# Last routing round, block table and two experts' matrices moved into the attention part, row loads moved to the sync engine, rows sent as two float16 halves

## The chip, the cores and the metric

The program runs on one core of one Trainium2 chip. Its engines are PE (TensorE, matmuls), DVE (VectorE), ACT (ScalarE), POOL (GpSimd) and SP (SyncE, which here only issues DMAs). The metric is the device time of one execution in microseconds (us). The kernel before took 1436.2 us, the median of 3 runs (1433.78 to 1436.82).

## The reference, cut to what matters

One decoder layer on x of 16 x 256 x 256 (4096 tokens of 256 numbers), float32: self attention with 16 heads and a position bias, cross attention to a context of 120 rows, and a mixture of 8 experts. After each of the three, a residual sum and a layer norm.

```python
x = _layernorm(x + attention(x))
x = _layernorm(x + cross_attention(context, x, mask))
# the expert part, on x_flat = x.reshape(4096, 256)
logits = x_flat @ gate_w.T                                   # 8 logits a token
probs = softmax(logits)
topk_probs, topk_idx = top_k(probs, 2)
hidden = relu(einsum('th,ehf->tef', x_flat, w1) + b1)        # 256 -> 1024 per expert
all_out = einsum('tef,efh->teh', hidden, w2) + b2            # 1024 -> 256
y = sum over the 2 chosen experts of all_out * topk_probs
out = _layernorm(x + y)
```

## The kernel before

**Two parts.** The function attention and the function experts each open a block of code with one instruction stream for each engine. At the end of a block all engines meet before any goes on, so nothing of experts starts before every stream of attention has ended.

**Attention** runs 19 steps (i = -1 to 17; the function iterations, L332) for 16 batches, as a pipeline: step i does batch i's self attention and batch i-1's cross attention, and ends batch i-2 with its layer norm. A step has eight sub-steps u. x2s is the normed batch, which enters the experts: ACT writes it (L1023), SP stores it as the start of the sums, YS (L512), and copies it by another DMA into X2R (L514). X2R holds all 4096 tokens on chip, 260 numbers each: the 256 of x2, the two chosen weights, the token's number and the first chosen expert. The weights of the 8 experts are meanwhile read, scaled and split into two float16 halves, which go to dW in DRAM (L457).

**Routing.** Each token goes to 2 experts. The class Router does this for a run of token tiles, in four rounds (ROUTES: 14, 14, 2 and 2 tiles of 128 tokens). DVE finds the maximum, the two best and their places, with a little help of ACT (exponentials) and PE (count). place (L196) leaves in posu the row at which each token stands in XS, a DRAM buffer sorted by expert, and POOL sends the rows there by indirect DMA (send_rows, L209), two for each tile of tokens. Rounds 0 to 2 run in attention, round 3 at the head of experts.

**The head of experts.** After round 3 DVE writes endi (the end of each expert's rows, L1441) and then the block table (RBi: where a block's rows start; BEi, BEf and PKi: its expert). SP loads the bias b2 as b2r (L1267) and the first expert's matrices W (L1270), waits for endi, writes eight stretches of filling rows (fill, L1281), and then loads the other seven experts (L1275). ACT waits for the table, the fills and all sends, and loads the first two blocks of rows (L1370).

**The expert loop** takes 71 blocks of 128 rows (blocks, L1241: 6 fixed steps, 10 rounds of 6, and fixed steps to the end). Of block j, in the order of each engine:

- ACT, step j: weigh(j-3) (ysc, L1399), xhalf(j+1) (xhi, L1383), the load of the rows of block j+2 into XB (L1369 reads the place into a register, L1370 issues), then two hhi (L1391).
- DVE, step j: row weights wsel and wv (L1511 to L1514), result(j-3) (yl L1520, yb L1523), HB (L1491), xlo(j+1) (L1484), hlo (L1499), HB, hlo.
- PE, step j: per f of 8, first (6 matmuls of L1320 on xhi, xlo and W, into HB) and second of block j-2 (L1330, L1331, into YP or R); between f = 3 and 4 the turn of block j+1 (two float32 transposes into XTp, L1302). It starts a step when xlo of its block is there.
- POOL, step j: the token numbers tok (L1575), and the indirect DMA that adds ysc to YS (L1584), one at a time.

Float16 halves stand for float32: x = xhi + xlo and h = hhi + hlo, and the products of two low halves are left out. Waits are on semaphores by their names: wait(act, "tok", j + 1) holds ACT until tok of block j is written.

**The end.** SP waits for all additions, loads YS again in eight pieces, and DVE, POOL and ACT do the last layer norm.

Of the kernel before, what the change touches and what calls it, by code (L numbers as in the profile page):

```python
# [37 lines left out]
TMAX = max(z - a for a, z in ROUTES)  # L38
STRIDE = T + P
# [44 lines left out]
def build(nc, ctx, ap):  # L84
# [12 lines left out]
    identb = sb("identb", [P, P], BF16)  # L97
    mhalf = sb("mhalf", [P, 4])
# [16 lines left out]
    outer = dict(ident=ident, identb=identb, mhalf=mhalf, LG=LG, X2R=X2R, SC=SC, b1c=b1c, dW=dW, XS=XS, YS=YS,  # L115
                 fill=fill, rt=rt)
    with ExitStack() as inner:
        attention(nc, inner, ap, outer, sem)
# [89 lines left out]

def send_rows(pool, sem, rt, XS, r, first, count):  # L209
# [9 lines left out]
def attention(nc, ctx, ap, outer, sem):  # L219

    ident, identb, mhalf, LG, X2R, SC, b1c, dW, XS, YS, fill, rt = (outer[n] for n in (
        "ident", "identb", "mhalf", "LG", "X2R", "SC", "b1c", "dW", "XS", "YS", "fill", "rt"))
# [6 lines left out]

    wq, wk, wv, wo = (sb(n, [P, KT, D]) for n in ("wq", "wk", "wv", "wo"))  # L230
# [41 lines left out]
    wst = [sb(f"wst{k}", [P, WC]) for k in range(2)]  # L272
    w16 = [sb(f"w16_{k}", [P, 2, WC], F16) for k in range(2)]
# [4 lines left out]
    b1t = sb("b1t", [P, NE, FT])  # L278

# [20 lines left out]


# [77 lines left out]
    router = [Router(rt, n, sem, BK[1][:, 0:2 * P], BK[1][:, 2 * P:4 * P]) for n in range(3)]  # L379
    ROUTE_EXPS = {(9, 1): 0, (B, 0): 1, (B + 1, 1): 2}  # L380
    ROUTE_COUNTS = {(9, 6): (0, "V", 10), (B, 3): (1, "Oc", B - 2), (B + 1, 3): (2, "Oc", B - 1)}
# [11 lines left out]
    def _(sp):  # L393
# [13 lines left out]
        def later_loads():  # L407
# [10 lines left out]
            for name in ("ids", "tri", "desc", "jrow"):  # L418
                sp.dma_start(rt[name][:, :], ap[name]).then_inc(sem("ld_route"), 16)
# [40 lines left out]
        def fill_rows(i):  # L460


            if not isinstance(i, int) or i != 0:
                return
            sp.wait_ge(sem("ld_fill"), 16)
            sp.dma_start(XS[NE * STRIDE:NE * STRIDE + P, :], fill[:, :]).then_inc(sem("wr_fill"), 16)
            sp.dma_start(YS[T:T + P, :], fill[:, 0:D]).then_inc(sem("wr_fill"), 16)

        def step(i, mode):
# [38 lines left out]
            if on(i):  # L508
                write_parts("ck", i)
            if on(i - 2):  # L510
# [3 lines left out]
                sp.dma_start(X2R[:, bass.ds(QT * (i - 2), QT), 0:D], x2s[:, :, :]).then_inc(sem("wr_x2"), 16)  # L514
# [10 lines left out]
        sp.wait_ge(sem("wr_x2"), 32 * B)  # L525
        sp.wait_ge(sem("wr_fill"), 32)
        for k in range(2):
            sp.wait_ge(sem(f"wr_w{k}"), 16 * NE)
# [220 lines left out]
    def _(dve):  # L749
# [5 lines left out]
        dve.wait_ge(sem("ld_const"), 16)  # L755
        dve.tensor_copy(identb[:, :], ident[:, :]).then_inc(sem("identb"), 1)
# [76 lines left out]
        def item(name, b, i):  # L833
# [3 lines left out]
            if name == "V":  # L837
                wait(dve, "ld_rows", 64) if isinstance(i, int) and i < 0 else None
                wait(dve, "ones", 3) if isinstance(i, int) and i < 0 else None
# [78 lines left out]
        def routes(u, i):  # L918
# [25 lines left out]
            elif i == B + 1:  # L944
# [7 lines left out]
                elif u == 3:  # L952
                    router[2].place(dve, chain)

# [24 lines left out]
        iterations(step, dve, chain, 8 * 3 + 8)  # L979

    @block.scalar
    def _(act):
# [30 lines left out]
        def late(c, b):  # L1013
# [4 lines left out]
            if c:  # L1018
                wait(act, "wr_x2", 32 * b)
# [5 lines left out]
            ins.then_inc(sem("x2" if c else "x1"), 1)  # L1025

# [50 lines left out]
        def step(i, mode):  # L1077
            for u in range(2 * NG):
# [10 lines left out]
                first_part(u, 1, i)  # L1089
                weights(u, i, mode)  # L1090
# [6 lines left out]
    def _(pool):  # L1097
        chain = Chain(pool, sem("pool_chain"), nc, (sem("ones"), 3))
# [3 lines left out]
        pool.memset(minus[:, QT:QT + 1], 0.0).then_inc(sem("minus"), 1)  # L1102
        pool.memset(minus[:, 0:QT], -1.0).then_inc(sem("minus"), 1)
        pool.memset(rt["ones"][:, :], 1.0).then_inc(sem("ones_r"), 1)
        widths = [n for n in range(TMAX + 1) if f"keep{n}" in rt]
        for n in widths:
# [568 lines left out]
```

## Time and profile before

The profiled execution took 1431.88 us, its span (first to last instruction) is 1430.1 us.

| stretch, us | what | PE busy | DVE busy | ACT busy | granted PE clock | DMA, GB/s |
|---|---|---|---|---|---|---|
| 0 to 843 | attention | 674.17 | 676.54 | 417.35 | 0.92 | 174 |
| 843 to 879 | end of the block, round 3, table, fills | 1.52 | 10.80 | 0.21 | 0.50 | 212 |
| 879 to 944 | first eight blocks, weights loading | 46.08 | 30.75 | 13.24 | 0.84 | 220 |
| 944 to 1377 | expert loop | 374.76 | 290.32 | 123.11 | 0.99 | 38 |
| 1377 to 1430 | last blocks, sums, last norm | 11.24 | 23.73 | 21.01 | 0.66 | 171 |

Busy is the time in which an engine executed instructions; the issuing of DMAs does not count. The granted clock is a share of full speed, 2.4 GHz; the lower of its two levels, 0.50, is 1.2 GHz. DMA is what all queues moved. A share of busy time says nothing yet of who waits for whom: that is read from timelines, where a row ends with the idle time before the instruction and what ended it.

### The profile page before, as it was taken

The page shows a single profiled execution, that of the slowest core. Times are in us where ns is not written, and L with a number is a line of the kernel's source. Part 1 is how long each engine was busy: PE and PEld are TensorE (multiplying, and loading weights), DVE is VectorE, ACT ScalarE, POOL GpSimd, SP SyncE. Part 2 cuts the span into 40 slices and gives each one's busy share as a digit, 9 for nine tenths or more (in the row PEclk, how much of TensorE's full clock was granted, in tenths as well). Part 3 has the DMA queues.
Part 4 walks back from the last instruction along what each step waited for, and adds up shares of the span by engine and source line. Part 5 has one row for each costly group of instructions (what it writes and reads, how often), then busy time and mean ns, then how long its engine had stood idle before and what let it go on. Part 6 is the DMA issues. An engine that isn't in the chain of part 4 may idle for free. (4 is left out here: it accounts for less than half of the span.)

```text
span 1430.1 us, 32810 instructions
## 1 busy us (share of the span) xinstructions
PE 1107.8 (77%) x9894; PEld 783.9 (55%) x9895; DVE 1032.1 (72%) x2469; ACT 574.9 (40%) x1026; POOL 489.2 (34%) x603
## 2 busy tenths in 40 slices
PE   3788899889888888888876332788888888888870
PEld 2456666666655555655544222566666666666650
DVE  2569999999888988998987423566666666666663
ACT  1345555555545556565654110222222322222224
POOL 2233433433344345445525621122222222222224
PEclk8789999999999999999998555999999999999995
DMA  8567686677665887898765427722222222222227
GB/s 210 106 162 168 166 207 142 155 176 173 125 120 148 218 201 170 237 244 222 191 193 174 146 99 273 268 40 37 37 37 37 43 39 37 37 37 37 41 32 242
DMA packets 152516, 194.00 MB, mean 136 GB/s; under 512 B 30508, under 2 KB 133820, under 8 KB 149195
## 3 DMA queue, kind: packets, MB, share of 16 engines
q1 hardware_dynamic: 127768, 165.21, 44.3%
q0 software_dynamic: 13296, 17.83, 7.5%
q10 hardware_dynamic: 11376, 9.98, 2.8%
q8 instruction: 42, 0.69, 0.2%
q14 instruction: 34, 0.28, 0.1%
HBM read 122.63 MB, written 66.16 MB: 132 GB/s over the span
## 5 line engine op out<-in xcount | busy, mean ns | idle before, releaser
L1320 PE MATMUL HB<-xhi,W 128*128 128x128 f16 x2272 | 296.1, 224 | 61.6 <-DVE xlo L1484 56.3
L1320 PEld LDWEIGHTS HB<-xhi,W 128*128 x2272 | 204.7, 100 | 105.2 <-issue 87.1
L1584 POOL DMA_INDIRECT d_sums<-ysc,tok x71 | 111.0, 1563 | 369.7 <-ACT ysc L1399 348.2
L1320 PE MATMUL HB<-xlo,W 128*128 128x128 f16 x1136 | 228.2, 223 | 0.0
L1049 ACT ACTIVATE PT<-SB 128x1024 f32<-128x1024 f32 x128 | 131.1, 1024 | 142.2 <-PE SB L677 140.4
L777 DVE TENSOR_REDUCE mneg<-SA 128x4 f32<-128x1024 f32 x128 | 156.5, 1223 | 43.4 <-PE SA L629 41.5
L1499 DVE SCALAR_TENSOR_TENSOR hlo<-HB,hhi 128x512 f16<-128x512 f32 x142 | 98.2, 691 | 113.5 <-ACT hhi L1391 113.5
L1391 ACT ACTIVATE hhi<-HB 128x512 f16<-128x512 f32 x142 | 84.8, 597 | 159.1 <-DVE HB L1491 106.5
L1320 PEld LDWEIGHTS HB<-xlo,W 128*128 x1136 | 113.5, 100 | 51.1 <-issue 1.9
L1399 ACT ACTIVATE ysc<-yb,wv 128x256 f32<-128x256 f32 x71 | 36.1, 508 | 192.6 <-DVE yb L1523 189.9
L1491 DVE SCALAR_TENSOR_TENSOR HB<-HB,SC,b1c 128x512 f32<-128x512 f32 x142 | 106.6, 751 | 9.3 <-PE HB L1320 5.4
L677 PE MATMUL SB<-q_stack,k_stack 111*128 111x256 bf16 x512 | 80.9, 282 | 39.1 <-DVE q_stack L802 28.1
L1331 PE MATMUL YP<-W,hhi 128*128 x288 | 109.8, 382 | 1.7 <-DVE yb L1523 1.6
L1331 PE MATMUL R<-W,hhi 128*128 x280 | 107.2, 384 | 1.0
L629 PE MATMUL SA<-k_stack,q_stack 99*128 99x256 bf16 x512 | 79.4, 278 | 27.1 <-DMA k_stack<-d_k 16.4
L1053 ACT ACTIVATE PT<-SB 120x1024 f32<-120x1024 f32 x64 | 65.1, 1017 | 80.2 <-PE SB L685 63.3
L677 PEld LDWEIGHTS SB<-q_stack,k_stack 111*128 111x128 bf16 x512 | 47.5, 100 | 62.9 <-issue 33.6
L215 POOL DMA_INDIRECT d_rows<-X2R,posu x64 | 67.1, 1048 | 31.1 <-issue 17.4
L782 DVE TENSOR_REDUCE mneg<-SA 128x8 f32<-128x960 f32 x64 | 73.6, 1151 | 5.4 <-PE SA L646 3.0
L703 PE MATMUL AV<-PT,V 128*32 128x256 f32 x1024 | 75.5, 416 | 0.9 <-DVE ao L811 0.9
L629 PEld LDWEIGHTS SA<-k_stack,q_stack 99*128 99x128 bf16 x512 | 48.7, 101 | 47.3 <-issue 18.5
L717 PE MATMUL AV<-ident,avs 128*128 128x128 f32 x256 | 54.8, 296 | 20.1 <-issue 10.2
(211 smaller groups left out, 2466.5 us busy)
## 6 DMA issues: line engine op xcount, KB each, us to landing
wst<-in_w SPq DMA_DIRECT2D x32, 1024.0 KB, 8.3
d_w<-w SPq DMA_DIRECT2D x16, 1024.0 KB
W<-d_w SPq DMA_DIRECT2D x8, 2048.0 KB
k_stack<-d_k SPq DMA_DIRECT2D x96, 128.0 KB
XB<-d_rows ACTq DMA_DIRECT2D x71, 130.0 KB
d_q<-q_part SPq DMA_DIRECT2D x16, 384.0 KB, 5.9
d_k<-k_part SPq DMA_DIRECT2D x16, 384.0 KB, 2.7
q_stack<-d_q SPq DMA_DIRECT2D x16, 384.0 KB
```

Of the source, the lines that this page charges most:

```text
L629: mm = pe.matmul(SA[:, j, t * L:(t + 1) * L], stack["q"][0:PROD + PARTS, h, t * P:(t + 1) * P], stack["k"][0:PROD + PARTS, h, :], start=Tr ...
L677: mm = pe.matmul(SB[:, j, k * L:(k + 1) * L], stack["k"][:, h, k * P:(k + 1) * P], stack["q"][:, h, :], start=True, stop=True)
L703: mm = pe.matmul(AV[32 * j:32 * j + 32, 0:L], V[:, k, h, :], PT[:, slot, j, k, :], start=(k == 0), stop=(k == QT - 1))
L777: dve.tensor_reduce(mneg[:, :, 2 * half:2 * half + 2].rearrange("p t j -> p j t"), SA[:, :, :].rearrange("p j (t n) -> p j t n", n=L), AX. ...
L782: dve.tensor_reduce(mneg[:, :, :].rearrange("p t j -> p j t"), SA[:, :, 0:4 * LC].rearrange("p a (c n) -> p a c n", n=LC), AX.X, ALU.max, ...
L1049: act.activation(PT[:, slot, 2 * half:2 * half + 2, :, :].rearrange("p j k n -> p (j k n)"), SB[:, :, :].rearrange("p j n -> p (j n)"), AC ...
L1320: mm = pe.matmul(out, w.rearrange("p e n -> p (e n)"), x[n % 2][:, k, :], start=(k == 0 and half == 0 and x is xhi), stop=(k == KT - 1 and ...
L1331: mm = pe.matmul(YP[n % 2][:, :], hhi[n % 3][:, f, :], w, start=(f == 0), stop=(f == FT - 1))
L1391: act.activation(hhi[n % 3][:, 4 * c:4 * c + 4, :].rearrange("p f n -> p (f n)"), HB[n % 2][:, c, :], ACT.Relu).then_inc(sem("hhi"), 1)
L1491: dve.scalar_tensor_tensor(bank, bank, SC[:, 3:4], b1c[:, bass.ds(e, 1), 4 * c:4 * c + 4].rearrange("p e f -> p (e f)") .unsqueeze(2).to_b ...
L1499: dve.scalar_tensor_tensor(hlo[n % 3][:, 4 * c:4 * c + 4, :].rearrange("p f n -> p (f n)"), HB[n % 2][:, c, :], 0.0, hhi[n % 3][:, 4 * c:4 ...
L1584: pool.indirect_dma_start(YS, bass.IndirectOffsetOnAxis(ap=tok[n % 6][:, 0:1], axis=0), ysc[n % 2][:, :], None, compute_op=ALU.add).then_i ...
```

## The change

- Round 3 becomes a round of attention, in its last step (ROUTE_EXPS and ROUTE_COUNTS get an entry for it), and the block table becomes a function that DVE runs at the end of attention. The fills go to the end of attention on SP.
- The matrices of the first two experts are loaded in attention's last step into W, which now lies where attention's buffers wst and w16 lie; SP waits for the last of dW first. All loads of W are in two halves of 1 MB.
- XS gets its rows as two float16 halves in place of float32: ACT writes the high half into X2R (high), POOL the low half. The DMA from x2s to X2R goes; sends wait for x2lo instead.
- In the loop PE transposes float16, four tiles in place of two; ACT copies all four (xh), and DVE's xlo goes.
- SP loads the rows of all blocks; the first six have buffers of their own (XH).
- Constants of the routing are loaded and set in steps 1 and 2 instead of at the start.

The diff, cut to this (block_table holds the lines of the old table, unchanged):

```diff
@@ build
+    outer["W"] = nc.alloc_sbuf_tensor_at("W", [P, NE, 2, 2, WC], F16, offset=nc.sbuf_base)
@@ send_rows
-        pool.wait_ge(sem("wr_x2"), 32 * (t // QT + 1))
+        pool.wait_ge(sem("x2lo"), t // QT + 1)
@@ attention
+    def half_rows(b, half):
+        return X2R[:, bass.ds(QT * b, QT), :].bitcast(F16)[:, :, half * D:(half + 1) * D]
-    ROUTE_EXPS = {(9, 1): 0, (B, 0): 1, (B + 1, 1): 2}
+    ROUTE_EXPS = {(9, 1): 0, (B, 0): 1, (B + 1, 1): 2, (B + 1, 7): 3}
@@ attention, sync
+        def first_experts():
+
+            for k in range(2):
+                sp.wait_ge(sem(f"wr_w{k}"), 16 * NE)
+            for e in range(2):
+                if e:
+                    sp.wait_ge(sem("ld_W"), 32 * e)
+                for k in range(2):
+                    sp.dma_start(W[:, e, k].rearrange("p c n -> p (c n)"), dW[e, :, k].rearrange("p c n -> p (c n)")
+                                 ).then_inc(sem("ld_W"), 16)
+            if isinstance(i, int) and i == B + 1:
+                first_experts()
-                sp.dma_start(X2R[:, bass.ds(QT * (i - 2), QT), 0:D], x2s[:, :, :]).then_inc(sem("wr_x2"), 16)
+        sp.wait_ge(sem("table"), 1)
+        for e in range(NE):
+            end = sp.value_load(rt["endi"][0:1, e:e + 1], min_val=0, max_val=NE * STRIDE)
+            sp.dma_start(XS[bass.ds(end, P), :], fill[:, :]).then_inc(sem("wr_fill"), 16)
@@ attention, vector
+                elif u == 7:
+                    router[3].centre(dve, chain)
+                    router[3].shares(dve, chain)
...
+                    router[3].place(dve, chain)
+        block_table(dve, chain, sem, rt, cmp[:, :, :])
@@ attention, scalar
+        def high(b):
+
+            if not on(b):
+                return
+            wait(act, "x2", b + 1)
+            act.activation(half_rows(b, 0), x2s[:, :, :], ACT.Copy).then_inc(sem("x2hi"), 1)
+                if u == 6:
+                    high(i - 2)
@@ attention, gpsimd
+            if on(i - 2):
+                wait(pool, "x2hi", i - 1)
+                pool.tensor_tensor(half_rows(i - 2, 1), x2s[:, :, :], half_rows(i - 2, 0), ALU.subtract
+                                   ).then_inc(sem("x2lo"), 1)
             deviations("", i)
+        send_rows(pool, sem, rt, XS, 3, 0, 4)
@@ experts, sync
+        load_weights(2)
+        sp.wait_ge(sem("wr_fill"), 32 + 16 * NE)
+        sp.wait_ge(sem("table"), 2)
+        sp.wait_ge(sem("scatter"), 16 * 2 * NT)
+        for j in range(HEAD + 2):
+            wait(sp, "ld_XB", 16 * j)
+            load_rows(j, j)
+            if j % 2 and j // 2 + 3 < NE:
+                load_weights(j // 2 + 3)
+        load_weights(NE - 1)
+
+        def step(j, n):
+            if isinstance(j, int) and (j < HEAD or j + 2 >= NBLK):
+                return
+            wait(sp, "XT", j + 1)
+            wait(sp, "wv", j + 1)
+            wait(sp, "tok", j + 1)
+            wait(sp, "ld_XB", 16 * (j + 2))
+            load_rows(j + 2, n)
@@ experts, tensor
-            for k in range(KT):
-                mm = pe.transpose(XTp[:, k * P:(k + 1) * P], XB[n % 2][:, k * P:(k + 1) * P], ident[:, :])
+            rows = rows_of(j, n)[:, 0:D].bitcast(F16)
+            for k in range(2 * KT):
+                mm = pe.transpose(XTp[:, k * P:(k + 1) * P], rows[:, k * P:(k + 1) * P], identh[:, :])
-                wait(pe, "xlo", j + 1)
+                wait(pe, "xt", j + 1)
@@ experts, scalar
-            act.activation(xhi[n % 2][:, :, :], XTp[:, 0:D].rearrange("p (k n) -> p k n", k=KT), ACT.Copy
-                           ).then_inc(sem("xhi"), 1)
+            act.activation(xh[n % 2][:, :, :, :].rearrange("p a k n -> p (a k n)"), XTp[:, 0:2 * D], ACT.Copy
+                           ).then_inc(sem("xt"), 1)
-            if not (fixed and j + 2 >= NBLK):
-                more_rows(j, n)
@@ experts, vector
-        def xhalf(j, n):
-            wait(dve, "xhi", j + 1)
-            dve.tensor_tensor(xlo[n % 2][:, :, :], XTp[:, 0:D].rearrange("p (k n) -> p k n", k=KT),
-                              xhi[n % 2][:, :, :], ALU.subtract).then_inc(sem("xlo"), 1)
```

How the instructions stand now, at three places. ACT inside a round of the expert loop, before (TENSOR_LOAD and the ISA rows read the place of the next rows into a register; REGISTER_ALU rows are register work ahead of a wait):

```order
L1383 ACTIVATE xhi<-XTp 128x256
L1235 REGISTER_ALU
L1369 ISA
L1369 TENSOR_LOAD RBi
L1369 ISA x2
L1370 ISA
L1370 DMA XB<-d_rows 128x260
L1235 REGISTER_ALU
L1391 ACTIVATE hhi<-HB 128x512
L1235 REGISTER_ALU
L1391 ACTIVATE hhi<-HB 128x512
```

and of the change, the same stretch:

```order
L1469 ACTIVATE xh<-XTp 128x512
L1314 REGISTER_ALU
L1477 ACTIVATE hhi<-HB 128x512
L1314 REGISTER_ALU
L1477 ACTIVATE hhi<-HB 128x512
L1314 REGISTER_ALU
```

The register read and the row load no longer stand between the copy out of XTp and the two hhi.

SP from the end of attention into experts, before (L117 and L1265 are the end of one block and the start of the next):

```order
L512 DMA d_sums<-x2s 128x2x256
L514 DMA X2R<-x2s 128x2x256
L117 UNCONDITIONAL_BRANCH
L1265 UNCONDITIONAL_BRANCH
L1267 DMA b2r<-in_b 128x2048
L1270 DMA W<-d_w 128x8192
L1280 TENSOR_LOAD endi
L1280 ISA x2
L1281 ISA
L1281 DMA d_rows<-fill 128x260
L1280 TENSOR_LOAD endi
```

and of the change, from the start of experts (XH are buffers of rows, L1355 loads an expert's matrices in two halves):

```order
L1347 UNCONDITIONAL_BRANCH
L1349 DMA b2r<-in_b 128x2048
L1355 DMA W<-d_w 128x4096 x2
L1359 TENSOR_LOAD RBi
L1359 ISA x2
L1360 ISA
L1360 DMA XH<-d_rows 128x260
L1359 TENSOR_LOAD RBi
L1359 ISA x2
L1360 ISA
L1360 DMA XH<-d_rows 128x260
L1355 DMA W<-d_w 128x4096 x2
```

The fills are no longer in this block, and the row loads now stand on SP behind b2r and the third expert's matrices.

POOL at the end of attention, before (d_rows<-X2R are the sends; L117 is the end of the block, and the last four sends follow it):

```order
L215 DMA d_rows<-X2R,posu 33920x260 x24
L1130 TENSOR_SCALAR ve<-mv 128x2
L1131 TENSOR_TENSOR rstd<-ve,mhalf 128x2
L1133 TENSOR_TENSOR shift<-mv,rstd 128x2
L1134 TENSOR_TENSOR shift<-shift,minus 128x2
L215 DMA d_rows<-X2R,posu 33920x260 x8
L117 UNCONDITIONAL_BRANCH
L1566 UNCONDITIONAL_BRANCH
L215 DMA d_rows<-X2R,posu 33920x260 x4
```

and of the change (X2R<-x2s is the low half; L1217 to L1221 are the deviations of a norm):

```order
L259 DMA d_rows<-X2R,posu 33920x260 x24
L1261 TENSOR_TENSOR X2R<-x2s,X2R 128x2x256
L1217 TENSOR_SCALAR ve<-mv 128x2
L1218 TENSOR_TENSOR rstd<-ve,mhalf 128x2
L1220 TENSOR_TENSOR shift<-mv,rstd 128x2
L1221 TENSOR_TENSOR shift<-shift,minus 128x2
L259 DMA d_rows<-X2R,posu 33920x260 x8
L1261 TENSOR_TENSOR X2R<-x2s,X2R 128x2x256
L259 DMA d_rows<-X2R,posu 33920x260 x4
L125 UNCONDITIONAL_BRANCH
```

The last four sends now stand ahead of the block's end, behind the low half of the last batch.

## Rows read from the trace of the kernel before

**Rows 1.** busy time by stretch; columns in the first row

```profile
core 0: us, PE busy (x) PEld busy (x) DVE busy (x) ACT busy (x) POOL busy (x), PEclk, DMA share, GB/s
944.00:1377.00 433.00, 374.76 (x4132) 283.56 (x4129) 290.32 (x628) 123.11 (x250) 109.42 (x124) 0.99 0.25 38
```

**Rows 2.** timeline, DVE, loop: start, length, engine, line, operation, tiles [idle <-its end]

```profile
1089.80 0.27 DVE L1511 TENSOR_SCALAR wsel<-XB,BEf 128x1 f32<-128x1 f32 x1
...
1096.38 0.27 DVE L1511 TENSOR_SCALAR wsel<-XB,BEf 128x1 f32<-128x1 f32 x1
...
1097.57 0.48 DVE L1523 SCALAR_TENSOR_TENSOR yb<-YP,SC,yl 128x256 f32<-128x256 f32 x1
1097.97 0.75 DVE L1491 SCALAR_TENSOR_TENSOR HB<-HB,SC,b1c 128x512 f32<-128x512 f32 x1
```

**Rows 3.** timeline, ACT, the same step

```profile
1098.17 0.51 ACT L1399 ACTIVATE ysc<-yb,wv 128x256 f32<-128x256 f32 x1 [2.43 <-DVE yb L1523]
1098.58 0.36 ACT L1383 ACTIVATE xhi<-XTp 128x256 f16<-128x256 f32 x1
1099.22 0.35 ACTq L1370 DMA_DIRECT2D XB<-d_rows  x1
1099.70 0.60 ACT L1391 ACTIVATE hhi<-HB 128x512 f16<-128x512 f32 x1 [0.76 <-PE R L1331]
```

**Rows 4.** timeline, PE, first and last matmul of a step

```profile
1093.27 0.23 PE L1320 MATMUL HB<-xhi,W 128*128 128x128 f16 x1 [0.64 <-DVE xlo L1484]
...
1098.79 0.38 PE L1331 MATMUL R<-W,hhi 128*128 x1
```

**Rows 5.** timeline, PE, the ninth turn and the last

```profile
944.17 0.30 PE L1302 MATMUL XTp<-ident,XB 128*128 128x128 f32 x1
...
1373.83 0.39 PE L1302 MATMUL XTp<-ident,XB 128*128 128x128 f32 x2
```

**Rows 6.** timeline, POOL, last send of attention

```profile
847.25 0.96 POOL L215 DMA_INDIRECT d_rows<-X2R,posu  x1 [0.30 <-issue]
```

**Rows 7.** timeline, SP, head of experts (a length is that of all issues, x8)

```profile
853.42 0.35 SPq L1267 DMA_DIRECT2D b2r<-in_b  x1
...
861.17 8.54 SPq L1281 DMA_DIRECT2D d_rows<-fill  x8
869.76 51.38 SPq L1275 DMA_DIRECT2D W<-d_w  x7
```

**Rows 8.** timeline, DVE, routing and table in experts

```profile
853.54 0.17 DVE L150 TENSOR_REDUCE small<-LG 128x2 f32<-128x16 f32 x1 [10.65 <-PEq L117]
...
860.00 0.16 DVE L1441 CAST endi<-cum 128x8 int32<-128x8 f32 x1
...
867.42 0.20 DVE L1469 CAST BEi<-BEf 128x72 int32<-128x72 f32 x1
```

**Rows 9.** chain that ended last, head of experts: start, length, what

```profile
869.38 3.25 DMA d_rows<-fill
...
873.62 5.19 DMA XB<-d_rows
...
879.51 8.42 DMA XB<-d_rows
```

**Rows 10.** timeline, ACT, the last block, which issues no load

```profile
1375.97 0.51 ACT L1399 ACTIVATE ysc<-yb,wv 128x256 f32<-128x256 f32 x1 [2.35 <-DVE yb L1523]
...
1377.06 0.60 ACT L1391 ACTIVATE hhi<-HB 128x512 f16<-128x512 f32 x1 [0.32 <-DVE HB L1491]
```

**Rows 11.** busy time by stretch, b2r and the first matrices

```profile
853.40:862.00 8.60, 1.46 (x6) 1.36 (x6) 5.70 (x32) 0.21 (x1) 1.33 (x2) 0.50 0.92 360
```

**Rows 12.** timelines, ACT and POOL, sub-steps 6 and 7 of one iteration

```profile
620.28 1.02 ACT L1053 ACTIVATE PT<-SB 120x1024 f32<-120x1024 f32 x1 [1.98 <-PE SB L685]
...
622.37 0.22 POOL L1130 TENSOR_SCALAR ve<-mv 128x2 f32<-128x2 f32 x1 [4.08 <-DVE mv L865]
```

**Rows 13.** line L826 of DVE: durations in ns, minimum, median, maximum

```profile
L826 DVE TENSOR_TENSOR mr<-mneg,MTp x128: 166/167/1272, 35.3 to 802.7; 128x8 f32<-128x8 f32 x128
```

More of the change, by code:

```diff
@@ L228, in ps @@
         return ctx.enter_context(nc.psum_tensor(name, shape, dt))
+    W = outer["W"]
+    wst = [sb(f"wst{k}", [P, WC]) for k in range(2)]
+    w16 = [sb(f"w16_{k}", [P, 2, WC], F16) for k in range(2)]
     wq, wk, wv, wo = (sb(n, [P, KT, D]) for n in ("wq", "wk", "wv", "wo"))
@@ L460, in fill_rows @@
         def fill_rows(i):
+            if isinstance(i, int) and i == 1:
+                for name in ("ids", "tri", "desc", "jrow"):
+                    sp.dma_start(rt[name][:, :], ap[name]).then_inc(sem("ld_route"), 16)
             if not isinstance(i, int) or i != 0:
@@ L838, in item @@
                 wait(dve, "ld_rows", 64) if isinstance(i, int) and i < 0 else None
-                wait(dve, "ones", 3) if isinstance(i, int) and i < 0 else None
+                wait(dve, "ones", 5) if isinstance(i, int) and i < 0 else None
                 wait(dve, "AV", NG * b)
@@ L1018, in late @@
             if c:
-                wait(act, "wr_x2", 32 * b)
+                wait(act, "wr_x2", 16 * b)
+                wait(act, "x2lo", b)
             else:
@@ L1097, in _ @@
     def _(pool):
-        chain = Chain(pool, sem("pool_chain"), nc, (sem("ones"), 3))
+        chain = Chain(pool, sem("pool_chain"), nc, (sem("ones"), 5))
         pool.memset(V[:, :, :, :], 1.0).then_inc(sem("ones"), 1)
@@ L1239, in wait_apart, with rows_of @@
             apart(nc, eng, sem(name), val, (sem(held), count))
+    def rows_of(j, n):
+        return XH[j] if isinstance(j, int) and j < HEAD else XB[n % 2]
     def blocks(step, eng, chain=None, per=0, start=None):
@@ L1317, in first @@
             for k in range(KT):
-                for half, x in ((0, xhi), (0, xlo), (1, xhi)):
+                for half, x in ((0, 0), (0, 1), (1, 0)):
                     w = W[:, bass.ds(e, 1), 0, half, k * F + f * P:k * F + (f + 1) * P]
-                    mm = pe.matmul(out, w.rearrange("p e n -> p (e n)"), x[n % 2][:, k, :],
-                                   start=(k == 0 and half == 0 and x is xhi), stop=(k == KT - 1 and half == 1))
+                    mm = pe.matmul(out, w.rearrange("p e n -> p (e n)"), xh[n % 2][:, x, k, :],
+                                   start=(k == 0 and half == 0 and x == 0), stop=(k == KT - 1 and half == 1))
             if f % 4 == 3:
@@ L1538, in step @@
                 hidden(j, n, e, 0)
-            if not (fixed and j >= NBLK - 1):
-                xhalf(j + 1, n + 1)
-            if now:
                 low(j, n, 0)
```

208 lines of the change are left out of this document (90 added, 118 removed).

## The prediction

> **What bounds the kernel now.** I read the page's 40 slices first, then the busy time by stage, the timelines of the expert loop, and last the chain of waits across the switch from attention to experts. The slices show two dense stages with a hole between them, near 840 to 940 us: PE's granted clock falls there, and DMA runs at its highest rates while the engines idle. Of the two dense stages the expert loop is where the change takes most out: from 944 to 1377 us PE is busy 374.76 of 433 us, VectorE 290.32, ScalarE 123.11 [rows 1]. No engine is full, so a ring of hand-overs must set the pace.
>
> The ring is VectorE and ScalarE. One step on VectorE goes from one choice of row weights to the next, 1089.80 to 1096.38, 6.58 us [rows 2]. Where a yb ends (1097.57 + 0.48, next instruction at 1097.97), ScalarE starts ysc at 1098.17, xhi at 1098.58, then reads a register and issues a row load at 1099.22, and only at 1099.70 begins the first hhi [rows 3], for which VectorE waits before its hlo. PE works from 1093.27 to about 1099.0 (start of its last matmul 1098.79 plus some 0.2), 5.74 us of a step, after an idle of 0.64 us put down to xlo [rows 4]. So PE follows. Loop steps average (1373.83 - 944.17) / 62 = 6.93 us from the ninth block's turn to the last one's [rows 5], and I take what that lies above 6.58 to be register work at the ends of the rounds, which the change leaves.
>
> In the hole, the switch of blocks comes first: POOL's last send ends at 848.2 [rows 6], SP's first load of the expert part is at 853.42 [rows 7]. Routing starts at 853.54, gives endi at 860.00, and the block table ends at 867.6 [rows 8]; eight fills take SP from 861.17 to 869.71 [rows 7], the last lands 3.25 us after its issue, and the first row load 5.19 us after its own, at 878.81; the second takes 8.42 [rows 9], with weights passing through on the other queue. From there to the ninth turn, 944.17 [rows 5], it is 65.4 us for eight blocks.
>
> **The loop: 37 us less.** ScalarE's register read and row load leave the step, xhi (256 columns) becomes a copy of 512, and xlo leaves VectorE. A copy of 512 columns lasts as hhi does, 0.60 us; the next instruction followed ysc (0.51) after 0.41 [rows 3], so I take 0.50 from the start of the copy to the start of what follows. hhi then starts 0.41 + 0.50 = 0.91 us after ysc, where it now starts 1.53 after: 0.62 us less. The other input of hhi, VectorE's HB, is through at 1097.97 + 0.75 = 1098.72, 0.55 after ysc [rows 2, 3], so it does not decide. xlo itself gives nothing more: VectorE sat waiting for hhi behind it. What speaks for this is the last block's step, which has no row load even now: hhi starts 1.09 us after ysc, held by HB alone [rows 10]. Behind the shorter ring PE is late next: 5.74 against a step of 6.58 - 0.62 = 5.96, close but under it. The four float16 transposes I cost as the two float32 ones they replace; nothing here shows them, and PE has the 0.22 us to hide them. Of 62 steps the last two have no load now, so 60 x 0.62 = 37 us. Bounds: if the copy took as long as 0.92 from start to start, 0.2 a step or 12 us; if HB alone decided, (1.53 - 0.65) = 0.88 or 53 us.
>
> The load now stands on SP, behind waits for XT, wv, tok and the load before it; nothing else is queued there in the loop. wv, the last of them, is ready before yb starts at 1097.57 [rows 2], so SP can issue at least 1.6 us ahead of ScalarE's 1099.22 [rows 3], and I cost the new waits at nothing.
>
> **The head: 25 us less.** Routing no longer waits out the switch: VectorE's 10.65 us idle [rows 8] goes, so endi comes at 849.4, the block table ends at 857.0 and the fills at 859.1. POOL finishes its eight sends at 848.2, then makes the low half (1.2), then the last four sends at 1.26 each (0.96 and an idle of 0.30) [rows 6], by 854.5. So SP is last out. Then the switch: 5.2 us as now (848.2 to 853.42), or nothing if POOL's sends alone were the reason. I take 5.2, the only row of it: 864.3. There SP issues b2r and two 1 MB halves of the third expert, and behind them the first row. Now b2r and W, also 3 MB, moved from 853.40 to 862.00 at 360 GB/s [rows 11], so about 8.6 us, plus 0.5: first row at 873.4, against 878.81.
>
> Rows after it: read and issue 0.7, landing 3.25 as the fill did, second row at +4. A weight load takes 51.38 / 7 = 7.3 us [rows 7] and stands between rows two and three: issued at +1.5, through at +8.9, third row at +9.5. From the third turn on, compute (6.1 a step, the loop's 5.96 and a little for its value loads) is slower than the rows, which come in pairs every 9.5 us. Ninth turn: 873.4 + 9.6 + 6 x 6.1 = 919.6, against 944.17: 25 us. Bounds: no switch cost and a first row as quick as 5.19, 32 us less; every row at 8.42 and a first row late by as much, 4 us more.
>
> **The attention part: 3 us more.** ScalarE's copy of the high half (0.6) stands before a wait of 1.98 us for PE, POOL's subtraction (about 1.2) before a wait of 4.08 us for VectorE's mv [rows 12]: hidden, and paid once each of 16 iterations if that cover went (10 and 19 us). SP loses 16 DMAs of 256 KB; the constants that move are not waited for at the start. What remains is VectorE. Its subtraction of two small tiles takes 0.167 us in the median and 1.272 at most [rows 13]: now and then it stands still while POOL works, which is 0 to 18.6 us for 16 new POOL instructions of 1.16. The median says most pass; I take one in six, 3 us.
>
> The Trainium skill (SBUF — State Buffer, "SBUF: two separate sides") says that GpSimd and VectorE share one port pair as an exclusive lock, held for the whole instruction, so the loser blocks fully. The range of that row agrees with it. By the rule alone each low half could stop VectorE for its full length, and the sum would be 15 us worse.
>
> **Sum.** The profiled execution took 1431.9 us (span 1430.1): 1431.9 - 37 - 25 + 3 = 1373. The median of the three runs, 1436.2, lies 4.3 us above it, so 1377.
>
> **Rivals.**
> - PE takes over. The idle of 0.64 us before PE's step may be the hand-over itself, not the wait for xlo. Then a step cannot go below 5.74 + 0.64 = 6.38: 0.20 a step, 12 us, and 1402. For it: PE has little slack left. Against: at the round's end that idle ended with xlo too, so a later input moves it. Chance 0.20.
> - The head gains nothing: rows and weights now share SP's queue and every second row stands behind 2 MB. At 8.42 us a row the ninth turn stays near 944, and the time is 1402. For: even from a queue of their own rows took 8.42. Against: with no weights ahead of it each second row should pass. Chance 0.13.
> - The port lock costs its full price: 1393. Against: the median of 0.167. Chance 0.05.
> - Slower: in the loop, SP's loads land late. Each is issued some 1.6 us earlier than now. If its path through SP took that lead back, and each then landed in 8.42 us where the first took 5.19 [rows 9], every turn would be 3.2 us late on a ring that is no shorter: 60 x 3.2 = 192 more, 1436 + 192 - 25 + 3, about 1606. It decides where a load comes later than the 1.6 us it has won and whatever slack it has now. Against: the weights are through by then, and DMA is busy 0.25 in the loop [rows 1]. Chance 0.04.
>
> **How the numbers follow.** The forecast has 0.58, with a range of its own from 1364 to 1393 (loop 28 to 45, head 18 to 30). The range to 1403 takes in the two cases at 1402 and the lock; 1360 at the low end leaves room for a cheap switch and a ring bound by HB. A measurement here tells about 0.2%, 3 us, from no change. All cases but the last stay over 30 us below: faster 0.95, the last one 0.04 slower, and 0.01 for a mixture that ends near zero.
>
> **What would show it.** In the loop: hhi about 0.9 us after ysc, steps of 5.96, PE idle near 0.2. At the switch: endi near 849.4, first row near 873, ninth turn near 920. In the attention part: x2s of each batch no later than now by more than 0.2 us an iteration. The forecast is wrong if PE waits for row loads inside the loop, if steps stay above 6.3, or if the ninth turn comes after 930.

## The result, and the profile after

The changed kernel takes 1378.4 us (median of 8 runs, 1375.3 to 1384.5), the kernel before in the same session 1436.5 us (median of 8, 1433.8 to 1439.7). The ratio is 0.960, with a 95% interval from 0.958 to 0.962. The forecast of 1377 us lies 1.4 us beside it. That is closer than its sum deserves: two terms came out almost as worked out, and the third, which was to cost 3 us, cost 14 between the two traces and some 8 by the medians, as is worked out below.

The span of the profiled execution went from 1430.1 to 1379.2 us, 50.9 less. I cut both traces at three marks that both kernels have: the last residual norm of attention (the start of the last x2s on ScalarE), the ninth turn and the last turn on TensorE. The view is busy time by stretch, first of the kernel before, from its first x2s on, then of the changed kernel; the number behind the stretch is its length.

```profile
core 0: us, PE busy (x) PEld busy (x) DVE busy (x) ACT busy (x) POOL busy (x), PEclk, DMA share, GB/s
150.93:837.73 686.80, 564.93 (x4480) 382.50 (x4478) 582.76 (x1431) 360.16 (x614) 292.91 (x353) 0.94 0.70 177
837.73:944.17 106.44, 50.71 (x481) 40.14 (x481) 41.89 (x115) 15.14 (x30) 19.54 (x24) 0.71 0.62 215
944.17:1373.83 429.66, 371.42 (x4092) 281.06 (x4093) 287.36 (x621) 122.33 (x248) 109.42 (x124) 0.99 0.25 38
```

```profile
153.43:854.26 700.83, 570.70 (x4480) 385.98 (x4478) 590.09 (x1431) 367.82 (x630) 311.42 (x374) 0.93 0.69 174
854.26:935.36 81.10, 47.00 (x497) 37.47 (x498) 39.14 (x110) 16.92 (x31) 20.22 (x24) 0.75 0.65 229
935.36:1324.11 388.75, 366.97 (x4219) 278.00 (x4218) 262.17 (x559) 129.10 (x248) 110.73 (x126) 1.00 0.28 43
```

| stretch | before | after | difference | forecast |
|---|---|---|---|---|
| start to the first x2s | 150.93 | 153.43 | +2.5 | 0 |
| first to last x2s | 686.80 | 700.83 | +14.0 | +3 |
| last x2s to the ninth turn | 106.44 | 81.10 | -25.3 | -25 |
| ninth to last turn | 429.66 | 388.75 | -40.9 | -37 |
| last turn to the end | 56.27 | 55.09 | -1.2 | 0 |
| sum | 1430.1 | 1379.2 | -50.9 | -59 |

So the profiled executions differ by 51 us where the sum said 59; the medians differ by 58. The profiled execution of before was 4.6 us below its median, that of after (1381.1 us) 2.7 above. The miss in the sum and this offset nearly cancelled. Put against the medians, the loop and the head as measured leave 40.9 + 25.3 - 58.1 = 8 us for the attention part. That is an estimate, as each length comes from one execution.

**The loop.** VectorE's rows of one step, from one wsel to the next, and ScalarE's of the same step (start, length, engine, line, operation, tiles, idle before with what ended it):

```profile
1028.39 0.26 DVE L1548 TENSOR_SCALAR wsel<-XB,BEf 128x1 f32<-128x1 f32 x1
...
1034.33 0.27 DVE L1548 TENSOR_SCALAR wsel<-XB,BEf 128x1 f32<-128x1 f32 x1
```

```profile
1030.19 0.51 ACT L1485 ACTIVATE ysc<-yb,wv 128x256 f32<-128x256 f32 x1 [2.44 <-DVE yb L1560]
1030.60 0.58 ACT L1469 ACTIVATE xh<-XTp 128x512 f16<-128x512 f16 x1
1031.08 0.59 ACT L1477 ACTIVATE hhi<-HB 128x512 f16<-128x512 f32 x1
```

The step is 5.94 us where it was 6.58 [rows 2]. It is one of the shortest of a round; a whole round of six steps, from turn to turn, went from 41.7 to 37.5. hhi starts 0.89 after ysc, where it was 1.53 with the register read and the row load between them [rows 3]. The copy of both halves lasts 0.58, the copy of 256 columns lasted 0.36.

**The head.** SP and VectorE at the switch, and TensorE's first, third, ninth and last turn:

```profile
867.44 8.73 SPq L591 DMA_DIRECT2D d_rows<-fill  x8
877.80 0.35 SPq L1349 DMA_DIRECT2D b2r<-in_b  x1
878.21 0.90 SPq L1355 DMA_DIRECT2D W<-d_w  x2
879.94 9.21 SPq L1360 DMA_DIRECT2D XH<-d_rows  x2
...
929.56 13.24 SPq L1360 DMA_DIRECT2D XB<-d_rows  x3
```

```profile
866.30 0.16 DVE L224 CAST endi<-cum 128x8 int32<-128x8 f32 x1
873.48 0.20 DVE L250 CAST BEi<-BEf 128x72 int32<-128x72 f32 x1
```

```profile
888.22 0.59 PE L1401 MATMUL XTp<-identh,XH 128*128 128x128 f16 x4 [23.03 <-DMA XH<-d_rows]
...
897.16 0.40 PE L1401 MATMUL XTp<-identh,XH 128*128 128x128 f16 x4 [0.17 <-DMA XH<-d_rows]
...
935.36 0.38 PE L1401 MATMUL XTp<-identh,XB 128*128 128x128 f16 x4
...
1324.11 0.39 PE L1401 MATMUL XTp<-identh,XB 128*128 128x128 f16 x4
```

Counted from the last x2s, so that the late attention part drops out: endi comes at +12.0, the first turn at +34.0 (it was 878.94 - 837.73 = +41.2), the ninth at +81.1. The wait of 10.65 us that VectorE had at the switch [rows 8] is gone.

**The attention part.** The first steady batches follow each other 43.3 us apart before the change (x2s at 194.11, 237.45, 280.79, 324.09) and 44.3 after (196.60, 240.96, 285.30, 329.60). One row holds the microsecond. Ahead of the matmul with the gate TensorE now stands idle, which it did not in the same place before:

```profile
252.75 1.06 PE L673 MATMUL BK<-gate,x2T 128*128 128x8 f32 x8 [0.94 <-DVE r L921]
```

VectorE's r is late there, and five instructions ahead of r, 7.9 us after each of the first three of these x2s, stands the reason. GpSimd and VectorE side by side:

```profile
204.51 1.16 POOL L1261 TENSOR_TENSOR X2R<-x2s,X2R 128x512 f16<-128x512 f32 x1 [4.35 <-ACT X2R L1106]
204.53 1.43 DVE L867 COPY cq_stack<-mts 15x1024 bf16<-15x1024 bf16 x1
```

The low half starts 0.02 us ahead of VectorE's copy. The copy takes 1.43 instead of 0.42 and ends 0.29 after the low half. Over the stretch the groups by line show this copy alone as longer (count, busy time, mean ns), before and after:

```profile
L802 DVE COPY cq_stack<-mts 15x1024 bf16<-15x1024 bf16 x59 | 24.9, 422 | 1.9
```

```profile
L867 DVE COPY cq_stack<-mts 15x1024 bf16<-15x1024 bf16 x59 | 32.9, 557 | 1.9
```

Seven of the copies carry the 8.0 us; each ends 0.28 to 0.29 after a low half ends. In four of them the low half had started 0.01 to 0.08 us ahead of the copy. In the other three the copy's row starts first, while a send of rows is on GpSimd, and the low half follows that send:

```profile
625.56 1.37 POOL L259 DMA_INDIRECT d_rows<-X2R,posu  x1 [0.30 <-issue]
626.77 1.64 DVE L867 COPY cq_stack<-mts 15x1024 bf16<-15x1024 bf16 x1
626.96 1.16 POOL L1261 TENSOR_TENSOR X2R<-x2s,X2R 128x512 f16<-128x512 f32 x1
```

The send alone does not stop the copy: before the change the copy at 572.23 lies wholly within a send (571.36, 1.42 long) and takes 0.42. No other line of VectorE that is 2 us or longer in this stretch changed its busy time by more than 0.4.

### The profile page after: what moved, and what is told of

Same layout as the page of the kernel before. It is cut to its first block and busy times, and to the rows that moved or that the text cites. A ratio compares the mean times of both kernels' runs of the same rounds, so it can differ in the third digit from the quotient of the medians.

```text
span 1379.2 us, 33011 instructions
## 1 busy us (share of the span) xinstructions
PE 1106.0 (80%) x10036; PEld 781.6 (57%) x10037; DVE 1010.9 (73%) x2399; ACT 591.3 (43%) x1041; POOL 509.1 (37%) x619
## 5 line engine op out<-in xcount | busy, mean ns | idle before, releaser
L1419 PE MATMUL HB<-xh,W 128*128 128x128 f16 x3408 | 292.1, 221 | 25.1 <-DVE hlo L1536 11.0
L1419 PEld LDWEIGHTS HB<-xh,W 128*128 x3408 | 239.5, 98 | 119.0 <-issue 51.5
L693 PE MATMUL SA<-k_stack,q_stack 99*128 99x256 bf16 x512 | 82.7, 287 | 29.1 <-DMA k_stack<-d_k 19.6
L693 PEld LDWEIGHTS SA<-k_stack,q_stack 99*128 99x128 bf16 x512 | 49.8, 104 | 49.9 <-issue 21.9
L1429 PE MATMUL YP<-W,hlo 128*128 x252 | 68.7, 273 | 0.0
L1429 PE MATMUL R<-W,hlo 128*128 x245 | 66.8, 273 | 0.0
```

The costliest lines, as they stand in the source:

```text
L693: mm = pe.matmul(SA[:, j, t * L:(t + 1) * L], stack["q"][0:PROD + PARTS, h, t * P:(t + 1) * P], stack["k"][0:PROD + PARTS, h, :], start=Tr ...
L1419: mm = pe.matmul(out, w.rearrange("p e n -> p (e n)"), xh[n % 2][:, x, k, :], start=(k == 0 and half == 0 and x == 0), stop=(k == KT - 1 a ...
L1429: pe.matmul(YP[n % 2][:, 0:D], hlo[n % 3][:, f, :], w[:, 0:D], start=False, stop=False)
```

## The experiments

The theories at the start: the attention part loses its time to that copy (A there), or to something else that the change put in, such as ScalarE's high copy in the chain to the next x2s, or the moved constants. For the loop: the place of the row load was worth the gain, or the halves were. For the head: which of its parts held. Eight kernels ran. In the table all lengths are read from each kernel's own trace, as in the result. The edits are shown shortened: `...` and comments stand for lines left out, and conditions for the first and last blocks, semaphore increments and full slices are not shown.

| kernel | first to last x2s | last x2s to first turn | to ninth turn | ninth to last turn | median, us | ratio to before, 95% |
|---|---|---|---|---|---|---|
| before | 686.8 | 41.2 | 106.4 | 429.7 | 1436.5 | 1 |
| after | 700.8 | 34.0 | 81.1 | 388.8 | 1378.4 | 0.960 (0.958 to 0.962) |
| low half held | 686.1 | 33.6 | 80.7 | 388.8 | 1368.4 | 0.954 (0.950 to 0.959) |
| two rows first | 704.1 | 26.7 | 84.1 | 390.8 | 1385.7 | 0.966 (0.962 to 0.970) |
| loads on ScalarE | 692.8 | 33.4 | 80.5 | 428.4 | 1414.8 | 0.988 (0.982 to 0.994) |
| xh early | 705.8 | 33.4 | 82.1 | 386.3 | 1373.5 | 0.955 (0.950 to 0.960) |
| low half on VectorE | 690.6 | 34.2 | 82.2 | 389.0 | 1368.7 | 0.954 (0.949 to 0.958) |
| held, and xh early | 692.0 | 33.5 | 80.9 | 386.4 | 1364.4 | 0.951 (0.948 to 0.954) |
| no matrices ahead | 699.2 | 33.8 | 96.7 | 390.0 | 1389.6 | 0.967 (0.963 to 0.971) |
| fills split | 704.1 | 34.2 | 81.8 | 389.4 | 1373.3 | 0.957 (0.953 to 0.960) |

The ratios are to runs of the kernel before in the same session (medians 1436.5 for the changed kernel; 1434.1 for the held low half, two rows first, loads on ScalarE and xh early; 1436.6 for the other four). Medians of four to eight runs whose extremes lie 8 to 16 us apart: differences of 3 us between two of them say nothing, and the columns of the trace are what is read.

The first column needs care, as each length is of one execution. Six kernels have GpSimd make the low half as in the changed kernel (after, two rows first, loads on ScalarE, xh early, no matrices ahead, fills split), and yet they took from 692.8 to 705.8 us. Up to the tenth x2s they took 417.5 to 422.4, the kernel before 413.2, the two held ones 413.8 and 413.9, and the low half on VectorE 415.2: there the kinds stand apart. From the tenth on they overlap: 273.4 to 285.7 for the six, 273.6 before, 272.1 and 278.2 held, 275.4 on VectorE. The clock granted to TensorE in that part, 0.84 to 0.89 over the ten kernels (0.87 before, 0.85 after), does not put them in this order either.

**Low half held.** GpSimd waits for VectorE's copy before it makes the low half.

```
                 wait(pool, "x2hi", i - 1)
+                wait(pool, "auxc", NG * (i - 1) + 3) if on(i - 1) else None
                 pool.tensor_tensor(half_rows(i - 2, 1), x2s, half_rows(i - 2, 0), ALU.subtract)
```

> The changed kernel, but GpSimd starts each low half only when VectorE's copy of the cross group's maxima into cq_stack (the third of the batch before) has ended; nothing is left out. Theory A (VectorE's copy stands still for the length of a GpSimd subtraction that starts just ahead of it, 1.43 us instead of 0.42): the copy is 0.42 again, batches follow each other 43.3 us apart instead of 44.3 in the stretch from 200 to 330 us, the last x2s comes 8 to 14 us earlier than 854.26, and the time falls from 1378 to between 1364 and 1370. Theory B (the attention part is longer through ScalarE's high copy, the moved constants or the slower start): the last x2s stays within 2 us of 854 and the time within 1375 to 1381.

The same place in the same batch, GpSimd and VectorE:

```profile
200.86 0.42 DVE L867 COPY cq_stack<-mts 15x1024 bf16<-15x1024 bf16 x1
201.31 0.29 DVE L876 TENSOR_TENSOR ao<-AV,rc 128x128 f32<-128x128 f32 x1
201.42 1.16 POOL L1262 TENSOR_TENSOR X2R<-x2s,X2R 128x512 f16<-128x512 f32 x1 [4.94 <-DVE cq_stack L867]
201.52 1.15 DVE L847 TENSOR_REDUCE mneg<-SA 128x8 f32<-128x960 f32 x1
```

The low half now starts 0.6 us later after its x2s (8.49 against 7.91), beside VectorE's reduction, which keeps its 1.15 us. The copies are back to 25.0 us in all (424 ns each), the batches to 43.35 us, and the stretch from first to last x2s to 686.1, as before the change. The last x2s came 18.6 us earlier than after the change, more than A's 8 to 14: 14.8 from this stretch, the rest because this execution reached its first x2s at 149.6. A stands, by the copies and the batches. The time fell to 1368, at the late end of what A gave and 10 us below the changed kernel; the 14.8 is between two executions, and this one was 6.9 below its kernel's median.

**Low half on VectorE.** The subtraction moves to the end of VectorE's last unit of an iteration; GpSimd has none.

```
+                if u == 2 * NG - 1 and on(i - 2):
+                    wait(dve, "x2hi", i - 1)
+                    dve.tensor_tensor(half_rows(i - 2, 1), x2s, half_rows(i - 2, 0), ALU.subtract)
```

> The changed kernel, but VectorE makes the low half itself, at the end of each iteration's last unit, and GpSimd makes none; nothing is left out. Theory A (what costs in the attention part is that VectorE's copy stands still behind GpSimd's subtraction): the copies into cq_stack are 0.42 again; VectorE pays some 0.69 us an iteration instead (as its hlo of the same size), partly in its idle time, so from the first x2s to the last 686 to 697 us, against 700.8 with the low half on GpSimd and 686.1 with it held back; time 1366 to 1376. Theory B (the wait chain high copy, low half, next x2s is what costs, wherever the low half is made): first to last x2s 700 us or more, time 1378 or more.

690.6 us, 3.8 over the stretch before the change, though VectorE carries 15 subtractions of 0.68 in it. The copies take 24.8 us in all again, and the time is 1368.7, as with the low half held. ScalarE's high copy and the wait of the next x2s for the low half are as in the changed kernel, so they are not what cost the time. B falls.

**Loads on ScalarE.** The loop's row loads go back to where they were.

```
-        blocks(step, sp)               # SP's loop of row loads
...
             xhalf(j + 1, n + 1)
+            more_rows(j, n)      # waits wv, tok, ld_XB; reads the row's place; issues the load on ScalarE
             hidden(j, n)
```

> The changed kernel, but the row loads of the loop are issued by ScalarE again, behind xh and ahead of the first hhi, as before the change. Theory A (the loop's step is the ring yb, ysc, xh, hhi, hlo, and the load's place in it was worth the gain): hhi starts 1.5 to 1.65 us after ysc instead of 0.90, the step is 6.55 to 6.65 instead of 5.95, 60 steps, so 36 to 42 us slower: 1414 to 1420. Theory B (the gain came from the row halves: no xlo on VectorE, one copy on ScalarE): the step stays below 6.1 and the time below 1388.

```profile
1038.80 0.51 ACT L1483 ACTIVATE ysc<-yb,wv 128x256 f32<-128x256 f32 x1 [2.44 <-DVE yb L1560]
1039.21 0.58 ACT L1467 ACTIVATE xh<-XTp 128x512 f16<-128x512 f16 x1
1039.86 0.35 ACTq L1460 DMA_DIRECT2D XB<-d_rows  x1
1040.33 0.60 ACT L1475 ACTIVATE hhi<-HB 128x512 f16<-128x512 f32 x1 [0.54 <-issue]
```

hhi is 1.53 after ysc again, the steps (turn to turn) are 6.6 to 6.75 in four of a round's six, and the loop takes 428.4 us against 429.7 before the change. So with the halves in place the load's place is worth 39.6 us, and the halves with the load on ScalarE are worth 1.3. A stands. What SP's loads would give without the halves was not run.

**xh early.** ScalarE copies the next block's rows ahead of ysc.

```
+            xhalf(j + 1, n + 1)
             weigh(j - LAG, n - LAG)
-            xhalf(j + 1, n + 1)
             hidden(j, n)
```

> The changed kernel, but ScalarE makes the copy xh of the next block ahead of ysc instead of behind it. Theory A (the ring through ScalarE still sets the step at 5.95): hhi starts about 0.65 us after ysc, held by HB alone, and PE with its 5.72 us of matmuls is late next: step 5.72 to 5.80, 60 steps, 9 to 14 us less, 1364 to 1369. Theory B (at 5.95 PE with its hand-over is the bound already): step and time unchanged, 1376 to 1380. Theory C: the wait for the transposes holds ysc back; step above 6.0, slower.

```profile
1052.65 0.60 ACT L1469 ACTIVATE xh<-XTp 128x512 f16<-128x512 f16 x1 [2.05 <-PE XTp L1401]
1053.19 0.51 ACT L1485 ACTIVATE ysc<-yb,wv 128x256 f32<-128x256 f32 x1
1053.78 0.60 ACT L1477 ACTIVATE hhi<-HB 128x512 f16<-128x512 f32 x1
```

```profile
1054.41 0.69 DVE L1536 SCALAR_TENSOR_TENSOR hlo<-HB,hhi 128x512 f16<-128x512 f32 x1 [0.66 <-ACT hhi L1477]
1055.32 0.76 DVE L1528 SCALAR_TENSOR_TENSOR HB<-HB,SC,b1c 128x512 f32<-128x512 f32 x1 [0.22 <-PE HB L1419]
```

hhi starts 0.59 after ysc, yet the four short steps of a round stay at 5.92 to 5.98 from turn to turn. Now VectorE waits for TensorE's HB, and no TensorE row of these steps shows an idle time. B is right: at 5.95 TensorE is the bound already. What the edit gives in the loop is 2.5 us, at the rounds' ends: their two long steps are 7.18 and 6.17 where most of the changed kernel's are 7.17 and 6.50. The time, 1373.5, is 2.5 below B's range; the runs of this kernel lie 16 us apart.

**Two rows first.** The first two rows are loaded ahead of b2r and the third expert's matrices.

```
-        sp.dma_start(b2r, ...)
-        load_weights(2)
         for j in range(HEAD + 2):
             load_rows(j, j)
+            if j == 1:
+                sp.dma_start(b2r, ...)
+            if j % 2:
+                load_weights(j // 2 + 2)
+        load_weights(NE - 2)
         load_weights(NE - 1)
```

> The changed kernel, but SP issues the first two row loads of the expert part ahead of b2r and the third expert's matrices, and the later matrices each one pair of rows later. Theory A (the first row's 8.1 us from issue to landing are 3 MB that stand ahead of it): it lands 2 to 3 us after its issue, first turn 6 to 8 us earlier after the switch; the ninth turn wins at most 5 us, as all matrices still pass before it, so 1373 to 1379. Theory B (a first row takes 5 to 8 us whatever is ahead, as 5.2 before the change): first turn within 2 us of now, time 1378 or some us above.

```profile
872.88 3.21 SPq L1357 DMA_DIRECT2D XH<-d_rows  x2
...
906.51 18.19 SPq L1352 DMA_DIRECT2D W<-d_w  x6
926.08 16.28 SPq L1357 DMA_DIRECT2D XB<-d_rows  x3
```

```profile
875.13 0.58 PE L1401 MATMUL XTp<-identh,XH 128*128 128x128 f16 x4 [15.75 <-DMA XH<-d_rows]
...
932.54 0.61 PE L1401 MATMUL XTp<-identh,XB 128*128 128x128 f16 x4 [7.89 <-DMA XB<-d_rows]
```

The first turn follows its row's issue by 2.25 us and comes 7.3 us earlier after the last x2s: A. But the last three experts' matrices now stand ahead of the ninth row on SP, where it was two, and TensorE waits 7.89 us for it; the ninth turn is 3 us later than in the changed kernel, not up to 5 earlier. 7 us were won and 10 lost, and with 1385.7 the time is above A's 1379.

**No matrices ahead.** All eight experts' matrices go between the head's row loads.

```
-            if isinstance(i, int) and i == B + 1:
-                first_experts()
...
-        load_weights(2)
+        load_weights(0)
             if j % 2:
-                load_weights(j // 2 + 3)
+                load_weights(j // 2 + 1)
+        for e in range(5, NE):
+            load_weights(e)
```

> The changed kernel, but no expert's matrices are loaded in the attention part; all 8 experts' go between the row loads of the head, in the same order as now (the first expert's ahead of the first row, two more at the end of the row of loads). Theory A (the head's row loads stand in SP's one queue behind the matrices, and the ninth row's load behind all of them): first turn as now after the switch, but the load of the ninth row 12 to 15 us later, and the ninth turn 8 to 12 us later after the last x2s than 81.1; time 1386 to 1391. Theory B (the preload was worth nothing, the gain of the head is the earlier routing alone): ninth turn within 2 us of 81.1, time 1376 to 1381.

```profile
911.66 25.19 SPq L1345 DMA_DIRECT2D W<-d_w  x8
938.01 21.97 SPq L1350 DMA_DIRECT2D XB<-d_rows  x4
```

```profile
944.70 0.61 PE L1392 MATMUL XTp<-identh,XB 128*128 128x128 f16 x4 [15.73 <-DMA XB<-d_rows]
```

The first turn stays where it was, at +33.8. The ninth row's load comes 90.0 us after the last x2s instead of 75.3, and the ninth turn 15.6 later. A holds, with a price above its 8 to 12. So of the head's 25.3 us, some 15 are due to the two experts' matrices loaded early.

**Fills split.** ScalarE issues four of the eight fills.

```
-        for e in range(NE):
+        for e in range(0, NE, 2):            # SP; the odd ones on ScalarE
```

> The changed kernel, but ScalarE issues four of the eight fills, beside SP's four. Theory A (the switch waits for the last engine to be out plus about 1.6 us, and SP's fills are last now): SP is out some 4 us earlier, then VectorE's block table decides, and b2r comes 2 to 3 us earlier after the last x2s than 23.5 us; first turn as much earlier. Theory B (GpSimd's last send plus some 5.4 us sets it, as 5.2 stood before the change): b2r stays at 23.5 within 0.3 us. Time 1374 to 1379 either way.

```profile
867.67 4.10 SPq L591 DMA_DIRECT2D d_rows<-fill  x4
878.06 0.34 SPq L1354 DMA_DIRECT2D b2r<-in_b  x1
```

```profile
871.52 0.98 POOL L259 DMA_INDIRECT d_rows<-X2R,posu  x1 [0.30 <-issue]
```

SP is out at 871.77, 17.3 us after the last x2s instead of 21.9, and b2r comes 23.6 us after the last x2s, as in the changed kernel (23.5). It follows the end of GpSimd's last send, 872.50, by 5.56. In the changed kernel that is 5.53, and before the change it was 5.2 [rows 6, 7]. The end of VectorE's block table does not set it either: b2r follows that by 4.12 in the changed kernel and by 3.02 with the low half on VectorE, where it still comes 5.54 after the last send. B.

**Held, and xh early.** Both edits together.

> The changed kernel with the low half held behind VectorE's copy and with xh ahead of ysc. If the two gains are of separate places they add: some 14 us in the attention part, 2 to 3 in the loop (its steps at 5.95 either way, only the rounds' ends shorter), together 1360 to 1366 and 0.947 to 0.953 of the kernel before. If the early xh is worth nothing beyond the spread of runs: 1364 to 1369, as with the held low half alone.

1364.4 us, median of 6 runs from 1358.1 to 1366.6: below the changed kernel, and 0.951 (0.948 to 0.954) of the kernel before. The loop takes 386.4 and the copies stay at 424 ns; the gains are of separate places. From first to last x2s it took 692.0, 6 us above the held low half alone. That excess is in the last six batches (278.2 against 272.2 from the tenth x2s on), where all these kernels scatter, those with one and the same attention part by 12 us; what makes it is open.

## Why the prediction was right, and where it was wrong

**The attention term failed.** "The median says most pass; I take one in six, 3 us": this step put 3 us where the two traces show 14.0 and the medians some 8, by the sum above. Three pairs of kernels differ in the low half alone (held, on VectorE, and held beside the early xh): their medians lie 10.0, 9.7 and 9.2 us apart, their ratios to the kernel before 8, 9 and 6 us. Two errors are in it.

First, it took the wrong instruction. The row it read, a subtraction of two small tiles with a median of 0.167 us [rows 13], says how often those tiles meet GpSimd at work. Which VectorE instruction would stand beside the low half was to be read from the timeline: ScalarE makes the high copy in its seventh sub-step, GpSimd sits idle and starts right behind it, and there VectorE copies the maxima into cq_stack.

Second, it made chance out of an order that the program fixes to within hundredths of a microsecond. In three iterations in a row the low half starts 7.9 us after x2s, 0.01 to 0.02 us ahead of the copy, and each lost 1.0 us. In five the copy starts 0.05 to 0.08 us ahead, and VectorE loses nothing. In the first iteration, VectorE and GpSimd:

```profile
161.17 0.42 DVE L867 COPY cq_stack<-mts 15x1024 bf16<-15x1024 bf16 x1
161.22 1.39 POOL L1261 TENSOR_TENSOR X2R<-x2s,X2R 128x512 f16<-128x512 f32 x1 [3.52 <-ACT X2R L1106]
```

Here GpSimd is 0.23 longer instead. The trace of before had the same thing in the open. Its copy into q_stack stands 0.06 us behind a GpSimd subtraction in one batch after the other, and takes 1.26 us:

```profile
170.16 1.04 POOL L1120 TENSOR_TENSOR q_part<-q_rest,minus 128x512 bf16<-128x512 f32 x1
170.22 1.26 DVE L802 COPY q_stack<-mts 15x1024 bf16<-15x1024 bf16 x1
```

The rival with the full price, 15 us more, got a chance of 0.05. The truth lies between the two: in seven of 16 iterations the copy stood still, for 8.0 us in all, where the step allowed 3. The other 6 us of the traces' 14 are not shown to be the low half's. Of the 14, 4.3 fall before the tenth x2s, where four stopped copies lost 4.0, and 9.7 behind it, where kernels with the low half unheld scatter by 12 us.

The rule of the Trainium skill that the prediction weighed and set low (SBUF — State Buffer, "SBUF: two separate sides") says that whichever of the two engines starts first keeps the shared port pair for its whole instruction. The four meetings where the low half started ahead of the copy fit it, and the five where the copy started ahead, with the low half at 1.35 to 1.39 instead of 1.16. The other three, behind a send, do not show it: there the copy's row starts 0.19 to 0.53 ahead and the copy still ends 0.29 after the low half; why, the rows do not say. The same place of the Trainium skill names the VectorE operations that it holds for: those in a two-port mode, and against a GpSimd instruction that reads SBUF those with two inputs there. Here the copy of bfloat16 stood still; ao and the reduction of SA, which read PSUM, ran beside GpSimd at their full speed (0.29 and 1.15).

**The loop was right in its size, for a reason half seen.** 40.9 against 37: hhi 0.89 after ysc (0.91 forecast), step 5.94 (5.96). The load's place carries it, as the kernel with the loads back on ScalarE shows. But the step "5.74 against 5.96, close but under it" mis-sized TensorE: it ran from the first to the last matmul of a step and left out what lies between two steps. TensorE's own step is 5.95, which the early xh shows. That the ring's forecast 5.96 and TensorE's 5.95 agree is coincidence, and the bounds' far end, 53 us, was not to be had at that step. The 4 us above the forecast are mostly what a round takes beyond six of its shortest steps, which the prediction left as it was: 2.2 us before, 1.9 after, in ten rounds. By the medians these 4 us nearly paid for what the attention term lacked, which is luck. The rival "PE takes over" was right that TensorE would be next, and wrong by 0.43 a step in its price.

**The head was right in its sum, by misses that nearly cancel.** The ninth turn came at 935.36 - 854.26 = 81.1 after the last x2s; forecast 919.6 - 837.73 = 81.9. The switch was put 5.2 behind SP's last fill. It runs from GpSimd's last send, as [rows 6, 7] would have allowed, so b2r came at +23.5 instead of +26.6. The first row was to land 9.1 after b2r's issue and took 10.3, 2.1 to its own issue and 8.1 from there. The third turn came 8.9 after the first (9.5 forecast), the ninth 47.1 after the first (46.2): 6.37 a step from the third on, not 6.1, with waits of 0.29 and 1.05 us of TensorE for an expert's matrices in it.

**The start and the end.** The first x2s came 2.5 later. Nine kernels that share this start had it from 144.3 to 153.4, and the kernel before at 150.9: this is scatter between executions, and nothing is to be read from it.

Of the signs that the prediction named, hhi at 0.9 after ysc and the steps came; TensorE's idle of 0.2 did not, as no idle time stands ahead of its short steps now. The sign of the attention part was wrong: x2s was to be late by no more than 0.2 us an iteration and was late by 1.0 in the steady ones. On the clock endi, the first row and the ninth turn all missed their marks (866.3 for 849.4, 888.1 for 873.4, 935.4 for 920), because the attention part ended 16.5 us late. So one of its signs of being wrong came, a ninth turn after 930, and what it caught was the attention part, not the head.

## What to carry to other kernels

When an edit adds work to GpSimd, look up in the timeline which VectorE instruction starts near the place where it will start, in each kind of iteration. A median over some other line is no chance for that meeting. Where the two starts lie within a few hundredths of a microsecond, as here, count on both orders. If they meet, let the added work wait for the instruction it would stop: here one wait, on an engine that had 4 us to spare, brought the copies back to 424 ns and the median down by 10 us.

Read a stretch from several executions before a difference of its length is given a cause: one and the same attention part took from 692.8 to 705.8 us here.

Take an engine's step from one first instruction to the next, not from first to last instruction: what lies between two steps belongs to the bound that is next.

## What the runs showed of the hardware beyond this

- Behind a block of instructions whose last GpSimd work is an indirect DMA, the next block's first SP instruction came 5.2 to 5.6 us after that DMA's row ended, whether SP's own last issue was 1.6 or 6.3 us before, and VectorE's last instruction 3.0 or 4.1.
- VectorE's copy of 15x1024 bfloat16 took 0.42 us within a GpSimd send of rows by indirect DMA (before, 572.23), and 1.43 us behind a GpSimd subtraction that started 0.02 us ahead of it.
- A row load of 130 KB landed some 2 us after its issue with nothing ahead of it in SP's queue, and 8.1 us after it behind 3 MB.
- ScalarE's copy of 128x512 from float16 in PSUM took 0.58 to 0.60 us, as long as the 0.60 of hhi from float32.
